# Second experts' bias rows, gate weights and unread products reordered; deferred shared rows moved ahead of the first half

### What does this kernel compute?

```python
x = x + _L0_xattn_ref(ctx_1024, _layernorm(x))
x = x + _L0_ffn_ref(_layernorm(x), ...)      # ends in y + z, with
    z = silu(xf @ ws1 + bs1) * (xf @ ws3 + bs3) @ ws2 + bs2
x = x + _L1_xattn_ref(_layernorm(x), ctx_1024, w_sim, b_sim, W_qv, b_qv)
    Sim = (hc @ w1)[:, :, None] + (hq @ w2)[:, None, :] + einsum('bid,bjd->bij', hc * w3, hq) + b_sim[0]
    A = softmax(Sim, axis=2);  hq_hat = einsum('bij,bjd->bid', A, hq)
    Batt = softmax(max(Sim, axis=2), axis=1);  hc_bar = einsum('bi,bid->bd', Batt, hc)[:, None, :]
    hcq = concat([hc, hq_hat, hc * hq_hat, hc * hc_bar]) @ W_qv + b_qv
x = x + _L1_ffn_ref(_layernorm(x), centroids, ln_g, ln_b, w1, b1, w2, b2)
    assign = argmax(x @ centroids.T);  alpha = sigmoid(affinity of the assigned expert)
    h = relu(_layernorm(x, ln_g[e], ln_b[e]) @ w1[e].T + b1[e])
    out = alpha * (x + h @ w2[e].T + b2[e]) + (1 - alpha) * x
```

### Which lines change?

In the cross attention the second deferred group's rows are formed with the first group's, before the first half, instead of in two places inside it; VectorE's gating of that group comes earlier to match. In the second experts the load of `b2` gets a semaphore of its own, starts when the fourth gather has landed (it waited for the side columns' store), and is waited for by VectorE alone, at the second tile. The increment and the reciprocal of the gate weight come before the last refinement steps. TensorE gets 14 products of 512 columns and 3 of 256 between the slot products, into a bank whose contents nobody reads.

```diff
--- before.py
+++ after.py
@@ -1647,16 +1647,12 @@
                         ins = pe.matmul(Ck[u][:, SIMC + i * C:SIMC + (i + 1) * C], hcT[g][u][:, kb, i * P:(i + 1) * P], qmod[:, b, kb, :],
                                         start=(kb == 0), stop=(kb == KD - 1))
                 ins.then_inc(q["sim"], 1)
-            if p == 0:
-                left_rows(1, 0)
             piece(p - 1, 1, 0, 0, 3)
             for u in range(2):
                 pe.wait_ge(q["nmx"], p * 2 + u + 1)
                 for i in range(TPB):
                     ins = pe.transpose(A[u][0:1, i * P:(i + 1) * P], nmx[u][:, i:i + 1], ident)
                 ins.then_inc(q["rowm"], 1)
-            if p == 0:
-                left_rows(1, 1)
             piece(p - 1, 1, 0, 3, 5)
             piece(p - 1, 1, 1, 0, 1)
             for u in range(2):
@@ -1712,8 +1708,9 @@
             for i in range(KD):
                 left_hidden(d, i)
         pe.wait_ge(s_yo, N_YO)
-        left_rows(0, 0)
-        left_rows(0, 1)
+        for d in range(DEFER):
+            for q2 in range(2):
+                left_rows(d, q2)
         for p in range(NP):
             if p // 2 < len(PARTS):
                 if p % 2:
@@ -1914,13 +1911,12 @@
             first_row(0, u)
             second_row(0, u)
             row_stats(0, u)
-            if u < 2:
-                left_gated(u, 1 - u)
+            if u + 1 < TPP:
+                left_gated((u + 1) // 2, (u + 1) % 2)
         variances(0)
         spread(0)
         left_add(0, 0)
         left_add(0, 1)
-        left_gated(1, 1)
         for p in range(NP):
             if p % 2 == 0 and p // 2 < len(PARTS):
                 dve.wait_ge(w_in[p // 2], 32)
@@ -1992,7 +1988,7 @@
         bank = [pb(ctx, f"f_bank{u}", [P, 512]) for u in range(8)]
         index_ps, rank_ps, tot_ps = bank[5], bank[6], bank[7]
 
-        w_in = sem("f_w_in")
+        w_in, b2_in = sem("f_w_in"), sem("f_b2_in")
         names = ("var root dve part root2 exp2 recip mask rank slot iota side side_out hot_e hot_p hot_l used idx row "
                  "xi xt xe w1a w1b hh ht1 ht2 yp yb yo xb").split()
         q = {n: sem("f_" + n) for n in names}
@@ -2016,7 +2012,7 @@
 
         xr_rows = xr_dram.rearrange("(t p) d -> p t d", p=P)
 
-        REFINED, VARIED, SCALED, REFINED2, ALL_PARTS = 3, 6, 7, 16, 19
+        REFINED, VARIED, SCALED, WEIGHED, REFINED2, ALL_PARTS = 3, 6, 7, 14, 17, 19
 
         @block.sync
         def _(sp):
@@ -2024,8 +2020,8 @@
                 sp.dma_start(w2[:, f:f + 1, :, :], a["l1_w2"][:, f:f + 1, :, :]).then_inc(s_w2, 16)
             for dst, name in ((b1[:, :, :], "b1"), (lgb[:, :, :], "lgb")):
                 sp.dma_start(dst, a[name]).then_inc(w_in, 16)
-            sp.wait_ge(q["side_out"], 16)
-            sp.dma_start(b2[:, :, :].rearrange("p e n -> p (e n)"), a["L1_ffn_b2"].rearrange("e n -> (e n)").partition_broadcast(P)).then_inc(w_in, 16)
+            sp.wait_ge(x_in[3], 16)
+            sp.dma_start(b2[:, :, :].rearrange("p e n -> p (e n)"), a["L1_ffn_b2"].rearrange("e n -> (e n)").partition_broadcast(P)).then_inc(b2_in, 16)
 
         @block.gpsimd
         def _(pool):
@@ -2057,12 +2053,12 @@
             step(pool.tensor_tensor(shift, nmr[:, :], mean2, ALU.subtract))
             step(pool.tensor_scalar(rs1, rstd[:, :], 1.0, None, ALU.add))
             step(pool.tensor_copy(nm1, nmr[:, :]))
+            pool.wait_ge(q["exp2"], 1)
+            step(pool.tensor_scalar(alpha, alpha, 1.0, None, ALU.add))
             refined(3)
             pool.wait_ge(q["recip"], 4)
             step(pool.tensor_tensor(rs2, rstd[:, :], t0, ALU.mult))
             step(pool.tensor_tensor(nm2, shift, t0, ALU.mult))
-            pool.wait_ge(q["exp2"], 1)
-            step(pool.tensor_scalar(alpha, alpha, 1.0, None, ALU.add))
 
             def fetch(n):
 
@@ -2120,7 +2116,7 @@
             act.wait_ge(q["part"], ALL_PARTS)
             act.wait_ge(q["iota"], 3)
             act.dma_start(xr_rows[:, :, D:D + SIDE], side[:, :, :]).then_inc(q["side_out"], 16)
-            act.wait_ge(w_in, 16 * 3)
+            act.wait_ge(w_in, 16 * 2)
             act.wait_ge(q["slot"], 2)
             act.wait_ge(k["s_w1"], 16 * E1)
 
@@ -2164,13 +2160,24 @@
             pe.matmul(rank_ps[:, 0:NT * NE], cst[:, C_TRI:C_TRI + P], oh, start=True, stop=True)
             pe.matmul(tot_ps[:, 0:NT * NE], cst[:, C_ONE:C_ONE + P], oh, start=True, stop=True).then_inc(q["rank"], 1)
 
+            def keep_busy(n, cols=512):
+
+                for _ in range(n):
+                    pe.matmul(bank[0][:, 0:cols], ident, cst[:, 0:cols], start=True, stop=True)
+
+            keep_busy(6)
+            pe.wait_ge(q["hot_e"], 1)
+            keep_busy(2)
             pe.wait_ge(q["hot_p"], 1)
             for t in range(NT):
                 if t % CHUNK == 0:
+                    if t:
+                        keep_busy(1, 256)
                     pe.wait_ge(q["hot_l"], t // CHUNK + 1)
                 ins = pe.matmul(index_ps[:, 0:NTL1], lo_hot[:, t, :], hi_hot[:, t, :],
                                 start=(t == 0), stop=(t == NT - 1))
             ins.then_inc(q["used"], 1)
+            keep_busy(6)
             pe.wait_ge(q["slot"], 2)
             pe.wait_ge(k["s_w1"], 16 * E1)
 
@@ -2251,6 +2258,8 @@
                               cst[:, C_IOTA:C_IOTA + NTL1].unsqueeze(1).to_broadcast([P, NT, NTL1]), ALU.is_equal).then_inc(q["hot_e"], 1)
             dve.wait_ge(q["part"], REFINED2)
             dve.reciprocal(t0, tt).then_inc(q["recip"], 1)
+            dve.wait_ge(q["part"], WEIGHED)
+            dve.reciprocal(side[:, :, 4], alpha).then_inc(q["side"], 1)
 
             def low_bits(c):
                 dve.tensor_tensor(lo_hot[:, c * CHUNK:(c + 1) * CHUNK, :], lohi[:, 0, c * CHUNK:(c + 1) * CHUNK].unsqueeze(2).to_broadcast([P, CHUNK, P]),
@@ -2260,8 +2269,6 @@
             dve.tensor_tensor(hi_hot, hi_hot, place[:, :].bitcast(F32).unsqueeze(2).to_broadcast([P, NT, NTL1]), ALU.mult).then_inc(q["hot_p"], 1)
             low_bits(0)
             low_bits(1)
-            dve.wait_ge(q["part"], ALL_PARTS)
-            dve.reciprocal(side[:, :, 4], alpha).then_inc(q["side"], 1)
             low_bits(2)
             low_bits(3)
             assign_tiles(dve, chain, r, etile[:, :], NE, NTL1, cst)
@@ -2303,13 +2310,15 @@
 
             for n in range(AHEAD):
                 rows_in(n)
-            dve.wait_ge(w_in, 16 * 3)
+            dve.wait_ge(w_in, 16 * 2)
             e = None
             for n in range(NTL1):
                 if n + AHEAD < NTL1:
                     rows_in(n + AHEAD)
                 before, e = e, expert(dve, n)
                 rectified(n, e)
+                if n == 1:
+                    dve.wait_ge(b2_in, 16)
                 if n:
                     results(n - 1, before)
             results(NTL1 - 1, e)
```

### What did one profiled run look like?

One profiled execution on the slowest core, in us unless ns is written; L12 is line 12 of the kernel. 1 busy time (PEld: TensorE's weight loads), 2 busy tenths in 40 slices (PEclk: granted clock), 3 DMA queues, 4 the chain that ended last, 5 costly groups with the idle time before them and its releaser, 6 DMA issues. The chain is left out here.

```text
span 1017.6 us, 16983 instructions
## 1 busy us (share of the span) xinstructions
PE 841.1 (83%) x4786; PEld 680.3 (67%) x4786; DVE 635.0 (62%) x1835; ACT 393.5 (39%) x1070; POOL 384.7 (38%) x410
## 2 busy tenths in 40 slices
PE   0775777743889968999988999992699999999995
PEld 0444434422435548999947888881699999999995
DVE  5774887997639945877675888877334343434331
ACT  1432122113864316666524454531343434343431
POOL 6574000000213467776153544103444444444431
PEclk9998555556999988999997999996799999999998
DMA  8002222231254004555653764146211111111100
GB/s 240 10 22 88 43 61 62 53 47 36 82 219 196 1 10 147 177 171 175 134 146 97 257 242 156 60 159 232 81 44 32 44 32 44 32 44 32 44 20 18
DMA packets 62046, 96.39 MB, mean 95 GB/s; under 512 B 18719, under 2 KB 50144, under 8 KB 60506
## 3 DMA queue, kind: packets, MB, share of 16 engines
q1 hardware_dynamic: 37863, 61.61, 18.9%
q0 software_dynamic: 10688, 29.27, 10.5%
q10 hardware_dynamic: 13408, 4.47, 1.8%
HBM read 63.82 MB, written 28.66 MB: 91 GB/s over the span
## 5 line engine op out<-in xcount | busy, mean ns | idle before, releaser
L2195 PEld LDWEIGHTS f_bank<-f_xT,ctx_sb 128*128 128x128 f32 x1248 | 147.0, 194 | 4.0 <-issue 2.2
L2195 PE MATMUL f_bank<-f_xT,ctx_sb 128*128 128x128 f32 x1248 | 147.4, 277 | 1.6 <-ACT f_xT L2131 1.6
L2210 PE MATMUL f_bank<-l_w,ctx_sb 128*128 x624 | 141.0, 380 | 0.0
L2210 PEld LDWEIGHTS f_bank<-l_w,ctx_sb 128*128 128x128 f32 x624 | 115.8, 190 | 14.0
L2298 DVE TENSOR_TENSOR xres<-f_bank,f_b 128x256 f32<-128x256 f32 x39 | 16.6, 425 | 169.1 <-PE f_bank L2210 169.1
L2085 POOL DMA_INDIRECT out<-xres,f_row_out x39 | 39.2, 1005 | 156.2 <-DVE xres L2301 156.2
L1519 POOL DMA_INDIRECT rows<-ys,slot x64 | 64.0, 1000 | 87.7 <-DVE xres L1739 44.9
L2131 ACT ACTIVATE f_xT<-f_bank,f_lgb 128x128 f32<-128x128 f32 x78 | 31.5, 453 | 164.9 <-PE f_bank L2183 164.9
L1174 PEld LDWEIGHTS banks<-l_w 128*128 128x128 f32 x640 | 76.6, 196 | 1.0
L1174 PE MATMUL banks<-l_w 128*128 128x128 f32 x640 | 76.6, 280 | 0.0
L931 POOL DMA_INDIRECT rows<-xn,e_gidx x56 | 58.3, 1041 | 21.4 <-issue 14.6
(11 more groups left out here) (363 smaller groups left out, 1787.0 us busy)
## 6 DMA issues: line engine op xcount, KB each, us to landing
l_w<-in_l_w SPq DMA_DIRECT2D x13, 1024.0 KB, 10.2
ys<-arena SPq DMA_DIRECT2D x20, 512.0 KB
xres<-in_x SPq DMA_DIRECT2D x4, 1024.0 KB, 9.5
l_w<-in_w SPq DMA_DIRECT2D x1, 4096.0 KB, 13.8
xr<-xres SPq DMA_DIRECT2D x8, 512.0 KB, 4.0
xn<-rows SPq DMA_DIRECT2D x6, 512.0 KB, 2.9
l_w<-in_l_w SPq DMA_DIRECT2D x1, 3072.0 KB, 9.6
l_w<-in_w SPq DMA_DIRECT2D x1, 2048.0 KB, 17.5
```

Of the source, the lines that this page charges most:

```text
L2195: ins = pe.matmul(bank[4 * u + f // 4][:, (f % 4) * P:(f % 4 + 1) * P], w1_now[:, kb, f * P:(f + 1) * P], xT[u][:, kb, :], start=(kb == 0) ...
L2210: ins = pe.matmul(bank[4 * u + RES][:, 0:D], hT[u][:, f, :], flat2(flat2b(w2[:, f:f + 1, bass.ds(e, 1), :])), start=(f == 0), stop=(f == F ...
```

### How fast was the old version?

| | before |
|---|---|
| median of 3 runs | 1009.8 us |
| profiled execution, time / span | 1019.38 / 1017.6 us |
| busy share PE / DVE / ACT / POOL | 83% / 62% / 39% / 38% |
| PE busy and granted clock, 534 to 554 us (first half) | 16.69 of 20 us, 0.76 |
| the same, 554 to 574 us | 19.05 of 20 us, 0.91 |
| the same, 574 to 593 us | 18.65 of 19 us, 1.00 |
| the same, 700 to 710 us (slots of the second experts) | 0.88 of 10 us, 0.50 |
| the same, 721 to 728 us (first tile's products) | 5.76 of 7 us, 0.74 |
| the same, 728 to 740 us | 12.00 of 12 us, 1.00 |

### What was expected?

TensorE was taken to bound the kernel on both sides of the two places touched, so earlier starts carry to the end. Gains 3.3 + 1.4 + 1.7 = 6.4 us, 0.6%, gave 1003.5 us, 8 times in 10 between 998.5 and 1008.5.

### Faster or slower?

Faster: a run takes 0.92% less time than it did.

| | before | after |
|---|---|---|
| median | 1014.31 us (1005.96 to 1019.45, 20 runs) | 1002.31 us (1000.25 to 1011.77, 20 runs) |
| profiled execution, time / span | 1019.38 / 1017.6 us | 1000.25 / 998.5 us |

The ratio after to before is 0.9908, 95% interval 0.988 to 0.9936: faster by about 0.9%. It goes with the means, 1004.06 and 1013.39 us; the medians alone would give 0.9882. Both kernels scatter over more than 10 us. So the profiled spans, 19.1 us apart, are compared here by stages that begin and end at the same instruction. In the table, halves 0 and 1 are the first two of the cross attention, a first transpose is L1633's, the slot products begin at `rank_ps`, and the expert products are L2195 before and L2202 after.

A forecast was written before the change was run, and what follows sets the result against it.

The forecast's parts named there:

- the three places of the gain: First half of the cross attention, 3.3 us; start to first product of the second experts, 1.4; first 32 expert products, 1.7.
- the first term: First half of the cross attention: moved row products fill TensorE's gap, keep the clock up, bring maxima forward; 3.3 us.
- a lower clock later in the half: First half of the cross attention: may take back 0.3 to 0.8 us of the 3.8 us traced.
- the place in the queue: Middle of the first half: deferred rows, 3.70 us, hold back the maxima's transposes; no separate size given.
- The second term: Start of second experts: earlier side rows and gather, no bias-load wait; first expert product from 721.46 to about 720.0, 1.4 us.
- The third term: Second experts: unread products raise the clock before the first 32 products, 5.35 us against 3.57 steady; 1.7 us taken.
- The way in which it could have ended slower: Second experts: unread products delay index products and lower the clock afterwards, experts a few per cent longer; about 1014 us.

### Why was the prediction nearly right, and which terms were off?

The forecast was 1003.5 us, in 998.5 to 1008.5, within 1% of before and faster by 6.4 us; the kernel took 1002.31 us, ratio 0.9908 (0.988 to 0.9936). The direction and the three places of the gain were right. The gain was larger than forecast: 8.5 us by the traces, and 12.0 us between the medians. That 1003.5 lies so near to 1002.31 is in part luck. The forecast started from 1009.8 us, the median of three runs of which two were among the faster ones; the median of 20 runs of the kernel before is 1014.31. (1009.8 less 6.4 is 1003.4; the forecast put 1003.5.)

**Main cause.** Of the 8.5 us that the change saved, 5.1 were saved from the first half of the cross attention to the second experts' start, and the main cause of it is TensorE's clock in that first half. Before, TensorE stood idle for 4.38 us ahead of the half, and the next 9.65 us, in which it was busy throughout, ran at a granted clock of 0.50, which is 1.2 GHz. The moved row products fill the gap, and the half starts at 2.4 GHz: its similarity products take 1.95 us instead of 3.65, and the half 15.35 us instead of 20.30. From the half's first transpose to the second experts' slot products the kernel took 160.65 us before and 155.59 after. With the row products left in their old places and only the gap filled with products that nobody reads, the half took 15.81 us and that way 155.56. But these unread products ran 2.3 us past the moment at which the first transpose could start, so that this kernel kept only 2.8 of the 5.1 us; that a fill of the right length would keep them all is argued and was not run. The moved rows fill the gap with work that has to be done anyway. With the row products moved to the end of the half and the gap left, the way took 162.05 us: the granted clock was 0.52 over the whole half. The Trainium skill, in "TensorE: Matmul & The Clock Gate", section "What's actually happening", says that the low clock is the default and activity releases it. These runs agree: the clock was at 0.50 after the idle 4.38 us, and at full speed at the start of the half where the gap was filled.

**The step that failed: the size and make-up of the first term.** The forecast took 3.3 us for the first half of the cross attention. It put the gain down to the clock together with row products no longer standing ahead of the maxima's transposes, traced 3.8 us to the second row minimum, and took 0.5 us off for a lower clock later in the half. The second row minimum came 4.6 us earlier: it ended 10.64 us after the half's first transpose (at 533.69) before, and 6.06 us after it (at 523.10) with the change. VectorE, before and then after:

```profile
543.92 0.41 DVE L1858 TENSOR_REDUCE a_gmn<-banks 1x1 f32<-1x256 f32 x1
```

```profile
528.75 0.41 DVE L1855 TENSOR_REDUCE a_gmn<-banks 1x1 f32<-1x256 f32 x1
```

The clock did fall later, and a group of 8 products took 3.67 us instead of 2.00, yet the next half, whose first transpose waited for ScalarE's normalized rows and not for those products, began 4.95 us earlier. So the term was 5.1 and not 3.3, and the place in the queue, which it named as a cause of its own, was worth about 0.5 us of the half once the clock was up.

**The second term, 1.4 us, measured 2.0, by another sum.** This term is the way from the slot products to the first expert product. The forecast had the side columns leaving 2.2 us earlier, so that the gather went out 0.9 us earlier; it kept the gather's own 4.3 us; and it let the way from the taken-up row to the first expert product shrink from 2.0 us to about 1.4.

- The side columns left 1.0 us earlier (14.56 us after the slot products instead of 15.57). GpSimd's two products before them began 0.35 us later, behind the moved increment, and still took 1.48 and 1.11 us beside VectorE. The gather went out 0.7 us earlier.
- What was missed is that the bias rows' load had slowed the gather: issue to pick-up fell from 4.28 to 2.86 us, 1.4 us. With the load alone moved, the gather landed after 2.83 us though nothing else had changed; with the changed kernel's load put back at its old event, the pick-up came after 3.88 us.
- From the taken-up row to the first product it was 2.13 us and not less than the 2.02 of before. ScalarE, which the load had kept waiting, did not hold the first product back measurably: from the first transpose to that product it was 1.46 us both before and with the load alone moved. And VectorE needed 0.77 us for scaling the row instead of 0.41, beside GpSimd's copy of the weights.

**The third term, 1.7 us for the unread products, measured 1.5 against the kernel before**, whose first 32 expert products took 5.35 us, where they took 5.18 to 6.47 in the kernels without unread products. The forecast's 1.7 us would have left 3.65 us for them; they took 3.87. Without its unread products the changed kernel lost 2.4 us.

**What no term held.** The medians are 12.0 us apart, 3.5 more than the stages account for. An earlier stage, untouched by the change, takes one of two courses some 9 us apart (last section). Of the 20 runs of before, 11 took 1013 us or more and 9 took 1006 to 1011.3; of those after, 5 took 1009 to 1012 and 15 took 1000 to 1003.6. The medians of the lower groups, 1009.8 and 1001.78 us, are 8.0 apart, close to the 8.5 of the traces. How often the long course comes differs from one series of runs to the next with the same kernel: in later series only 2 of 27 runs of the kernel before passed 1013 us. So the uneven filling of the groups need not come from the change, but that was not tested by itself.

**The way in which it could have ended slower**, unread products that delay the work behind them and lower the clock afterwards, is in part real but small: with the bias rows' load put back at its old event, the last group of unread products took 7.21 us instead of 5.40 and held the first transposes back by about a microsecond. A lower clock afterwards did not show: from the third tile's products to the end it was 282.43 us after the change and 282.41 before.

### What carries over to other kernels?

A few microseconds of idle TensorE can cost twice: the gap itself, and half speed after it, here for at least 9.65 us. Move independent work into the gap, or fill it, but with no more than the gap holds: a fill that ran 2.3 us over gave back nearly half of its gain. Before placing products "out of the way", compare the same products' durations in two stages of the trace: here 3.65 us in the first half against 1.91 in the next pointed to the clock rather than to the order. And take a large load off the moment in which a small gather on the critical chain runs, even where nothing waits for that load: here it cost the gather 1.0 to 1.4 us.

### What did the runs show of the hardware?

**One GpSimd product can be locked out for many VectorE instructions, and whether it is depends on the run.** Before the expert products of the first stage, GpSimd multiplies for the shared expert (L919) while VectorE builds one-hot tiles without a pause. Timeline of GpSimd, before:

```profile
340.98 1.26 POOL L919 TENSOR_TENSOR l_w<-l_w 128x512 f32<-128x512 f32 x1 [3.54 <-ACT l_w L989]
347.57 17.81 POOL L919 TENSOR_TENSOR l_w<-l_w 128x512 f32<-128x512 f32 x2 [5.33 <-ACT l_w L989]
```

VectorE over the same time, its first product after GpSimd's start and the last of the series, before:

```profile
348.06 1.22 DVE L1294 TENSOR_TENSOR l_w<-l_w,cst 128x1024 bf16<-128x1024 f32 x1
...
362.22 0.82 DVE L1297 TENSOR_TENSOR l_w<-l_w,l_mean 128x640 bf16<-128x640 bf16 x1
```

TensorE, before:

```profile
358.37 0.45 PE L1124 MATMUL banks<-l_w 128*128 128x80 bf16 x8
365.43 3.78 PE L1110 MATMUL banks<-l_w 128*128 128x256 f32 x8 [6.61 <-POOL l_w L919]
```

The same code after the change, GpSimd and then VectorE:

```profile
346.81 1.70 POOL L919 TENSOR_TENSOR l_w<-l_w 128x512 f32<-128x512 f32 x1 [5.32 <-ACT l_w L989]
352.69 1.36 POOL L919 TENSOR_TENSOR l_w<-l_w 128x512 f32<-128x512 f32 x1 [4.18 <-ACT l_w L989]
```

```profile
344.69 1.21 DVE L1294 TENSOR_TENSOR l_w<-l_w,cst 128x1024 bf16<-128x1024 f32 x1
...
347.30 2.29 DVE L1294 TENSOR_TENSOR l_w<-l_w,cst 128x1024 bf16<-128x1024 f32 x1
```

In one course VectorE's product waits for GpSimd's (2.29 us instead of 1.21) and all goes on. In the other GpSimd gets no turn until VectorE is through: VectorE's last product ends at 363.04 us and GpSimd's first at 364.16. GpSimd's two products take 17.81 us together, the first of them 16.59, TensorE idles for 6.61 us and then runs at half clock (L1110 takes 3.78 us, against 1.97 a little earlier). Of the eight traces two show the long course, that of before and that with the rows at the half's end, and these reach the first half at 533.7 and 532.0 us; the other six reach it at 523.1 to 525.8. From the start of that GpSimd product to the first deferred group's rows it is 178.1 and 178.2 us in the two, and 168.8 to 170.1 us in the six. That is the size of the gap between the two groups of times. The Trainium skill, in "SBUF — State Buffer", section "Who interferes with whom", says that a VectorE instruction with two SBUF inputs contends with a GpSimd instruction that reads SBUF, and that the shared port pair is an exclusive lock. The trace agrees that one waits for the other; it also shows a wait that lasts over many instructions in a row. What decides between the two courses is open.

**How long the low clock lasts after a start varies.** The same 32 expert products took 3.87 us in the two kernels whose unread products came ahead, and 5.18, 5.35, 5.48, 5.98, 6.05 and 6.47 us in the six without, with 3.57 us in the steady state. The Trainium skill, in "TensorE: Matmul & The Clock Gate", section "What's actually happening", calls the number of slow products run-variable, and these traces agree.
